# Two-layer cross attention: another order of the projections and the attention in the last slot that has both

**Trace summary.** The page is one execution under the profiler, slowest core; times in us unless marked ns, Lnnn a source line. Parts: engine busy times, 40 slices in busy tenths (PEclk is TensorE's granted clock), DMA queues, the critical chain, the costliest instruction groups (busy, mean ns, idle before and its releaser), DMA issues.

```text
span 329.8 us, 6046 instructions
## 1 busy us (share of the span) xinstructions
PE 320.8 (97%) x2103; PEld 247.0 (75%) x2103; DVE 238.1 (72%) x499; ACT 154.9 (47%) x372; POOL 75.7 (23%) x36
## 2 busy tenths in 40 slices
PE   8887999999999999999999999999999999999996
PEld 3655878787787878778787877878788787877754
DVE  5766678776867867777786777768677777867673
ACT  4246355371635627163562726356272644616350
POOL 1250221403222050222205022220502223040000
PEclk9999999999999999999999999999999999999999
DMA  7326034142343414234341333434133343413011
GB/s 267 115 82 208 0 112 161 50 141 94 101 162 112 159 53 117 101 111 159 111 159 48 99 123 111 159 111 147 60 100 123 111 159 104 148 66 95 2 64 64
DMA packets 25546, 36.85 MB, mean 112 GB/s; under 512 B 2496, under 2 KB 12864, under 8 KB 25536
## 3 DMA queue, kind: packets, MB, share of 16 engines
q1 hardware_dynamic: 25392, 36.71, 32.9%
q10 hardware_dynamic: 144, 0.01, 0.0%
HBM read 26.22 MB, written 10.49 MB: 111 GB/s over the span
## 4 chain that ended last, share of the span: by engine, by line
PE 91%; DVE 5%; ACT 2%; DMA 1%; issue 0%; DVEq 0%
PE ring_ps L639 39%; PE pv_ps L768 28%; PE s_ps L738 8%; PE ring_ps L688 4%; PE s_ps L730 4%; PE s_ps L654 3%; PE ring_ps L697 2%; PE s_ps L716 2%; DMA ctx_sb<-ctx_dram 1%; ACT probs L313 1%; DVE phig L483 1%; DVE v_l L484 1%; DVE ctx_l L449 1%; PE ring_ps L794 1%; DVE out_sb L521 0%
## 5 line engine op out<-in xcount | busy, mean ns | idle before, releaser
L264 POOL TENSOR_TENSOR ctx_l<-ctx_sb,ctx_h 128x1024 fp32r<-128x1024 f32 x15 | 36.0, 2399 | 163.5 <-DVE ctx_h L399 163.5
L313 ACT ACTIVATE probs<-s_ps,negmax 128x512 f32<-128x512 f32 x64 | 44.2, 697 | 43.5 <-DVE negmax L468 43.5
L768 PE MATMUL pv_ps<-pt_l,v_h 128*128 128x512 f32 x128 | 54.9, 429 | 0.0
L768 PE MATMUL pv_ps<-pt_h,v_h 128*128 128x512 f32 x128 | 52.2, 408 | 0.4 <-ACT pt_h L324 0.4
L768 PE MATMUL pv_ps<-pt_h,v_l 128*128 128x512 f32 x128 | 50.7, 396 | 0.0
L270 POOL TENSOR_TENSOR x_l<-x_sb,x_h 128x1024 fp32r<-128x1024 f32 x16 | 38.3, 2392 | 53.0 <-DVE x_h L405 53.0
L468 DVE TENSOR_REDUCE negmax<-s_ps 128x1 f32<-128x512 f32 x64 | 39.7, 683 | 9.7 <-PE s_ps L730 9.7
L639 PE MATMUL ring_ps<-pgv_wh,ctx_h 128*128 128x512 f32 x128 | 42.8, 415 | 1.0 <-DVE v_l L484 0.6
L483 DVE TENSOR_TENSOR phig<-ring_ps,pack_a 128x256 f32<-128x256 f32 x64 | 26.8, 419 | 22.2 <-ACT v_h L308 22.2
L639 PE MATMUL ring_ps<-pgv_wl,ctx_h 128*128 128x512 f32 x128 | 40.3, 396 | 0.2 <-DVE pgv_wl L452 0.2
L639 PE MATMUL ring_ps<-pgv_wh,ctx_l 128*128 128x512 f32 x128 | 40.0, 393 | 0.0
(11 more groups left out here) (80 smaller groups left out, 470.1 us busy)
## 6 DMA issues: line engine op xcount, KB each, us to landing
ctx_sb<-ctx_dram SPq DMA_DIRECT2D x16, 512.0 KB, 3.6
x_sb<-x_dram SPq DMA_DIRECT2D x16, 512.0 KB, 4.5
k_all<-k_dram SPq DMA_DIRECT2D x64, 128.0 KB, 2.7
out_dram<-out_sb SPq DMA_DIRECT2D x32, 256.0 KB, 2.1
k_dram<-k_parts SPq DMA_DIRECT2D x16, 128.0 KB, 1.9
pgv_raw<-w_pgv_dram SPq DMA_DIRECT2D x1, 512.0 KB, 4.6
pack_b<-w_pack_b_dram SPq DMA_DIRECT2D x1, 288.0 KB, 6.1
pack_a<-w_pack_a_dram SPq DMA_DIRECT2D x1, 224.0 KB, 4.9
```

Of the source, the lines that this page charges most:

```text
L264: nc.gpsimd.tensor_tensor(ctx_l[b.parity][:], ctx_sb[b.parity][:], ctx_h[b.parity][:].bitcast(F32), ALU.subtract).then_inc(ctx_l_done, 1)
L313: nc.scalar.activation(probs[:, j, :], s_ps[j][:], ACT.Exp, bias=negmax[:, j:j + 1], accum_out=rowsum[:, j:j + 1]).then_inc(exp_done, 1)
L768: last = nc.tensor.matmul(pv_ps[c][:], v[p][:, i, c * P:(c + 1) * P], pt[:, i, :], start=(step == 0), stop=(step == 3 * NT - 1))
```

**Timings so far.**

| | us |
|---|---|
| median of 3 runs | 333.44 (331.74 to 333.58) |
| profiled execution, time | 331.61 |
| profiled execution, span | 329.8 |
| PE busy | 320.8 (97%) |
| DVE busy | 238.1 (72%) |
| ACT busy | 154.9 (47%) |
| share of PE in the chain that ended last | 91% |

**Computes.**

```python
# layer 0: a non-local block without softmax
g_x = conv1x1(g_w, g_b, ctx).T; theta_x = conv1x1(theta_w, theta_b, x).T; phi_x = conv1x1(phi_w, phi_b, ctx)
W = einsum('bnc,bcm->bnm', theta_x, phi_x) / N
wy = conv1x1(w_w, w_b, einsum('bnm,bmc->bnc', W, g_x).T)
x1 = bn_gamma * (wy - bn_mean) * rsqrt(bn_var + EPS) + bn_beta + x
# layer 1: attention with softmax
q = einsum('bcn,dc->bnd', x1, Wq) + bq
k = einsum('bcn,dc->bdn', ctx, Wk) + bk
v = einsum('bcn,dc->bdn', ctx, Wv) + bv
attn = softmax(einsum('bnd,bdm->bnm', q, k), axis=2)
out = einsum('bcm,bnm->bcn', v, attn) + x1
```

**Modification.** In slot 14, TensorE's order was mt, transposes of batch 14, t1, attention steps 0 to 3, wy0, wy1, steps 4 to 9, q, steps 10 and 11 and the first four of the second half, scores, the next four. It becomes mt, t1, wy0, wy1, transposes, q, steps 0 to 4, scores, steps 5 to 11 and the first eight of the second half. Q of the last batch is written to the bank that wy0 had, not to `s_ps[2]`; so the wait for the low parts `pt_l` moves from q to the scores. ScalarE and VectorE take their copies in the matching order; VectorE's `save_out(14, 0)` moves behind the row maxima of the last batch.

```diff
+        def q_bank(batch):
+            return bank(batch, "wy0") if isinstance(batch.pair, int) and batch.number() == B - 1 else q_ps
...
                     if is_last_but_one(b):
                         save_mt(a)
-                        save_pt_high(b, False)
                         save_t1_high(a)
+                        save_pt_high(b, False, range(3))
                         save_q_high(a)
+                        save_pt_high(b, False, range(3, NT))
...
-                if is_last_but_one(b):
-                    save_q_low(a)
-                    save_out(b, 0)
-                else:
-                    save_k_low(a.plus(1))
-                    save_out(b, 0)
-                    save_q_low(a)
-                    split_x_high(b.plus(2))
+                save_k_low(a.plus(1))
+                save_out(b, 0)
+                save_q_low(a)
+                split_x_high(b.plus(2))
...
                 if not layer0:
+                    save_out(b.plus(-1), 0)
                     save_out(b.plus(-1), 1)
...
                 if is_last_but_one(b):
-                    save_pt_low(b, False, range(3))
                     save_t1_low(a)
-                    save_pt_low(b, False, range(3, NT))
+                    for c in range(CK):
+                        save_x1(a, c)
+                    save_pt_low(b, False, range(2))
+                    save_q_low(a)
+                    save_pt_low(b, False, range(2, NT))
                 else:
                     save_pt_low(b, False)
                     split_high(b.plus(2))
                     save_t1_low(a)
-                finish(a, b)
+                    finish(a, b)
...
-                if is_at_least(a, 1):
+                if is_at_least(a, 1) and q_bank(a) is q_ps:
                     pe.wait_ge(ptl_saved, count(a.plus(-1), NT, NT))
...
                 pe.wait_ge(ql_saved, count(b, 1, 1))
+                if q_bank(b) is not q_ps:
+                    pe.wait_ge(ptl_saved, count(b.plus(-1), NT, NT))
...
                 if is_last_but_one(b):
                     product_mt(a)
-                    transpose_probs(b, False)
                     product_t1(a)
-                    attend(b, 0, range(0, 4))
                     product_wy(a, 0)
                     product_wy(a, 1)
-                    attend(b, 0, range(4, 10))
+                    transpose_probs(b, False)
                     project_q(a)
-                    attend(b, 0, range(10, 3 * NT))
-                    attend(b, 1, range(0, 4))
+                    attend(b, 0, range(0, 5))
                     scores(a)
-                    attend(b, 1, range(4, 8))
+                    attend(b, 0, range(5, 3 * NT))
+                    attend(b, 1, range(0, 8))
```

More of the change, by code:

```diff
@@ L319, in normalise, with save_pt_high @@
                                      scale=rowinv[:, j:j + 1]).then_inc(probs_done_act, 1)
-            def save_pt_high(b, last_batch):
-                for i in range(NT):
+            def save_pt_high(b, last_batch, tiles=range(NT)):
+                for i in tiles:
                     act.wait_ge(pt_ready, count(b, NT, i + 1))
@@ L341, in save_q_high @@
                 act.wait_ge(q_ready, count(a, 1, 1))
-                nc.scalar.activation(q_h[:], q_ps[:, 0:P], ACT.Identity,
+                nc.scalar.activation(q_h[:], q_bank(a)[:, 0:P], ACT.Identity,
                                      bias=vec[:, COL_BQ:COL_BQ + 1]).then_inc(qh_saved, 1)
@@ L496, in save_q_low @@
                 dve.wait_ge(qh_saved, count(a, 1, 1))
-                nc.vector.scalar_tensor_tensor(q_l[:], q_ps[:, 0:P], vec[:, COL_BQ:COL_BQ + 1],
+                nc.vector.scalar_tensor_tensor(q_l[:], q_bank(a)[:, 0:P], vec[:, COL_BQ:COL_BQ + 1],
                                                q_h[:].bitcast(F32), ALU.add, ALU.subtract).then_inc(ql_saved, 1)
@@ L715, in project_q @@
                     for g in range(NT):
-                        last = nc.tensor.matmul(q_ps[g * D:(g + 1) * D, 0:P], wq[:, kk, :],
+                        last = nc.tensor.matmul(q_bank(a)[g * D:(g + 1) * D, 0:P], wq[:, kk, :],
                                                 x1[a.parity][:, kk, g * P:(g + 1) * P],
```

**Estimate beforehand.** The prediction took TensorE as the bound, busy without a gap, so the reorder could only lose or keep cover. Its terms, 0.4 + 0.5 + 0.9 - 0.2 = 1.6 us on 333.44, gave 335.0 us, range 332.9 to 336.7.

**Outcome.** New time over old: 1.0055, so slower.

The changed kernel takes 334.0 us in the median of 22 runs (333.62 to 335.9), the kernel before 332.15 us in 22 runs (331.74 to 333.77). The ratio is 1.0055, with a 95% interval of 1.0039 to 1.0071: slower by 1.85 us, beyond the uncertainty and within 1%.

A forecast was written before the change was run, and what follows sets the result against it.

The forecast's parts named there:

- T1 behind mt: In slot 14, t1 directly after mt waits for mt's copy and starts near 305.5 us instead of 305.12: 0.4 us lost.
- Wy0 behind t1: In slot 14, wy0 directly after t1 waits for t1's copy (0.41 us) with a hand-over on either side: 0.5 us lost.
- The scores behind the last pt_l: Last scores, after only five attention steps, wait for all four pt_l of the preceding batch: 0.8 to 0.9 us lost.
- What was given back: Around the last transposes, scores earlier relative to attention win 0.1 to 0.2 us of small gaps; 0.2 in the sum.
- earlier scores would shorten the last softmax: Strongest way to the other side: shorter stalls, and VectorE freed ahead of the last softmax, give 0.5 us: 332.9 us.
- a fall of the clock behind the waits: Worse case: the granted clock drops behind the stalls in slot 14, carrying the time past 337 us.

**Why the prediction was right, and which terms were off.**

**What bounded the kernel.** The prediction said that TensorE is the limit in slot 14, that the chain runs through it without a wait, and that a change of order which removes none of its work can only lose cover. That held. The main cause of the slowdown is the cover that was lost: TensorE was idle for 0.02 us between mt and the last batch's transposes before, and for 1.78 us after, 1.71 of it in three waits, at a granted clock of 1.00 in both. In a kernel that kept the rest of the change, the three new waits were taken away: nine attention steps stood ahead of the scores instead of five, and t1 and wy were multiplied from data that lay ready, so that the last batch's result is another. There mt to the end of the span took 25.71 us, against 27.74 with the change and 25.84 before it.

**T1 behind mt.** Predicted 0.4 us for ScalarE's copy of mt; measured 0.45. The old order had 1.75 us of transposes in between.

**Wy0 behind t1.** Predicted 0.5 us for the copy of t1; measured 0.46. Four attention steps had covered it.

**The scores behind the last pt_l.** Predicted 0.8 to 0.9 us; measured 0.80. Behind the end of q the five attention steps run for 1.3 us, while q_h, q_l and two pt_l take 2.0 us and the hand-over 0.14. With nine steps in their place the wait was gone and the kernel 0.85 us shorter. The size is right in part by luck. The prediction had VectorE at work without a break on two pt_l, q_l and two more pt_l, done 8.2 us behind the start of mt, and TensorE through the five steps at 7.4. Measured, the last pt_l was done at 8.74 and the scores started 0.14 behind it, while TensorE was through at 8.07. VectorE stood idle for 0.41 us until q_h was there, so q's own copies set the end, and TensorE came later too. The two misses nearly cancel.

**What was left out.** The prediction priced each wait at its idle time, and a wait costs more. With t1 and wy fed by data that were ready, which takes away 0.91 us of waits, mt to the transposes behind wy was 1.21 us shorter: t1 took 0.43 us of the chain instead of 0.68 and wy 1.59 instead of 1.65. With nine steps ahead of the scores 0.85 us were won for a wait of 0.80. The Trainium skill, "TensorE: Matmul & The Clock Gate", section "Part 2: What happens when you issue a matmul", states that in a stream the drain of one matmul overlaps the fill of the next, and that an isolated one can't hide it; the trace agrees, with 0.25 us more for a t1 that starts from an idle array. Not all that TensorE was busy longer (14.43 us against 14.00) is of this kind: with the waits gone, mt to the last transposes still took 14.13 us against 14.02, for a cause that was not tested.

**What was given back.** Predicted 0.2 us in the sum; measured 0.29, since the stretch from the first of the last transposes to the end went from 11.82 to 11.53 us. The normalisation of the first probabilities starts 0.85 us ahead of these transposes instead of 0.55, and the holes between them shrink: the two pairs that took 0.44 and 0.34 us of the chain take 0.22 and 0.26. So 1.21 and 0.85 for the waits with the slower start behind each and 0.11 that is left without a wait, less 0.29 given back, make 1.88 of the 1.90 us measured. The forecast was 1.6: it was short by the slower starts.

**The time.** The prediction added 1.6 us to a median of three runs, 333.44, and came to 335.0. With 22 runs the kernel before has 332.15. So the level was 1.3 us too high and the change 0.25 us too small, and the two misses in part cancel: the result, 334.0, is 1.0 us below the forecast. That it came so near is partly luck. The two groups of times, some 1.6 us apart, make a median of three a poor base.

**The ways to the other side.** One was that earlier scores would shorten the last softmax and give 0.5 us net. Counted from mt they were only 0.36 us earlier (8.87 us after, 9.23 before), because they waited; but they had nineteen attention steps behind them instead of eight. That did buy slack: with the eight keep-warm products gone and VectorE's second addition moved behind the normalisations, the changed kernel won 1.71 us and the kernel before 0.54, 1.17 less. But in the change as made VectorE waited 1.53 us for the end of the attention with its reciprocals behind, and TensorE then ran the keep-warm products. And even with a tail that takes the slack, the changed order stayed 0.73 us behind. The other was a fall of the clock behind the waits: it stayed at 1.00.

**What was shown not to cost.** The last q in wy0's bank alone, in the order of before, took 25.81 us from mt to the end, against 25.84.

**What to carry to other kernels.**

On an engine that is busy without a gap, a dependent chain (product, copy out of PSUM, next product) is free only with independent work between its links. Size each link's cover from the rows of the consumer (here copies of 0.3 to 0.4 us, and 2 us for q's two halves and two low parts), and count the slower start of the product behind a wait besides the wait. Before moving work forward to create slack, look at what stands behind it: here an addition and fixed keep-warm products held the tail at the attention's end, so the slack had no taker.

**What the runs showed of the hardware.**

Both kernels' times fall in two groups some 1.6 us apart, and the cause can be seen in a profile of the upper group. In the changed kernel each of the 8 executions of the upper group had a mean granted clock of 0.993 to 0.995, and each of the other 14 one of 0.998 to 1.000. This is TensorE in the kernel with nine steps ahead of the scores (span 332.7 us, mean clock 0.995), near the start:

```profile
31.13 0.70 PE L644 MATMUL ring_ps<-x_h,wtheta_h 128*128 128x512 f32 x2 [1.98 <-DVE v_l L489]
32.85 3.31 PE L745 MATMUL s_ps<-pack_a,probs 128*128 128x128 f32 x16
35.99 1.06 PE L693 MATMUL ring_ps<-phig 128*128 128x128 f32 x8
```

In the changed kernel's profile, which is of the lower group:

```profile
31.25 0.70 PE L644 MATMUL ring_ps<-x_h,wtheta_h 128*128 128x512 f32 x2 [2.00 <-DVE v_l L489]
32.72 1.91 PE L745 MATMUL s_ps<-pack_a,probs 128*128 128x128 f32 x16
34.47 0.72 PE L693 MATMUL ring_ps<-phig 128*128 128x128 f32 x5
```

The same idle time of 2.0 us ahead, the same products, and sixteen transposes in 3.31 us or in 1.91. From the first of these rows to the last it is 35.99 - 31.13 = 4.86 us in the one and 34.47 - 31.25 = 3.22 in the other, 1.64 us less, about the distance between the groups. The granted clock from 33.0 to 36.2 us was 0.58 in the first, a mean of stretches at 1.2 and at 2.4 GHz, and 1.00 in the second. So after one and the same wait the clock falls in some executions and not in others, and the 1.64 us that it costs is nearly as much as the whole effect of the change. The three shorter waits in slot 14 (0.45 to 0.80 us) were followed by no fall in any profile taken here.
